# A Mamba, attention and FFN layer: units of 512 tokens interleaved, and both products of the selective scan on GpSimd

**Profile.** One profiled execution on the slowest core, in us unless ns is written; L12 is line 12 of the kernel. 1 busy time (PEld: TensorE's weight loads), 2 busy tenths in 40 slices (PEclk: granted clock), 3 DMA queues, 4 the chain that ended last, 5 costly groups with the idle time before them and its releaser, 6 DMA issues. The chain is left out here.

```text
span 610.7 us, 5936 instructions
## 1 busy us (share of the span) xinstructions
PE 448.1 (73%) x1770; PEld 161.9 (27%) x1780; DVE 461.8 (76%) x506; ACT 279.9 (46%) x431; POOL 179.9 (29%) x98
## 2 busy tenths in 40 slices
PE   4875566666666878989978676666576677989886
PEld 1321111111111344333633111111110123434335
DVE  5799978998994576755277997899999747866624
ACT  4475333333334634773829623333332254476573
POOL 3015546556642100000000444566555311000010
PEclk9987887786768889999999877767777979999999
DMA  6000000000000000001010000000000000000000
GB/s 221 0 1 2 0 0 1 1 0 1 0 1 0 1 1 1 2 0 36 0 39 0 1 1 0 0 1 0 0 1 1 1 0 1 1 2 1 2 34 34
DMA packets 1763, 5.89 MB, mean 10 GB/s; under 512 B 320, under 2 KB 320, under 8 KB 1600
## 3 DMA queue, kind: packets, MB, share of 16 engines
q1 hardware_dynamic: 1728, 5.47, 2.4%
HBM read 4.42 MB, written 1.05 MB: 9 GB/s over the span
## 5 line engine op out<-in xcount | busy, mean ns | idle before, releaser
L308 POOL TENSOR_TENSOR hc_sb<-state_sb,crep_sb 128x1024 f32<-128x1024 f32 x64 | 150.3, 2349 | 123.8 <-DVE state_sb L753 113.5
L1080 PE MATMUL ps<-hc_sb,c_sb 128*32 128x512 f32 x256 | 89.0, 782 | 82.5 <-POOL hc_sb L308 70.9
L441 ACT ACTIVATE ps<-ps,nega_sb 128x512 f32<-128x512 f32 x112 | 74.1, 662 | 153.1 <-DVE state_sb L753 145.0
L719 DVE TENSOR_TENSOR drive_sb<-ps,brep_sb 128x1024 f32<-128x1024 f32 x64 | 78.1, 1222 | 18.7 <-PE ps L1005 17.2
L753 DVE TENSOR_TENSOR_SCAN state_sb<-ps,state_sb,drive_sb 128x512 f32<-128x512 f32 x64 | 78.7, 1266 | 0.0
L810 DVE TENSOR_REDUCE negmax_sb<-ps 128x1 f32<-128x128 f32 (+7 forms) x64 | 45.8, 752 | 21.0 <-PE ps L1112 20.7
L1005 PE MATMUL ps<-du_sb,c_sb 128*128 128x512 f32 x64 | 52.6, 967 | 8.9 <-DVE drive_sb L719 8.9
L753 DVE TENSOR_TENSOR_SCAN state_sb<-ps,drive_sb 128x512 f32<-128x512 f32 x48 | 55.8, 1204 | 0.0
L500 ACT ACTIVATE brep_sb<-ps 128x512 f32<-128x512 f32 (+3 forms) x96 | 41.4, 494 | 31.1 <-PE ps L1149 28.0
L319 POOL TENSOR_TENSOR delta_sb<-delta_sb,b_sb 128x512 f32<-128x512 f32 x4 | 4.2, 1040 | 165.5 <-DVE delta_sb L882 165.5
L1080 PEld LDWEIGHTS ps<-hc_sb,c_sb 128*32 128x32 f32 x256 | 10.4, 121 | 144.8 <-POOL hc_sb L308 116.7
(11 more groups left out here) (160 smaller groups left out, 715.1 us busy)
## 6 DMA issues: line engine op xcount, KB each, us to landing
x_sb<-x SPq DMA_DIRECT2D x3, 512.0 KB, 3.5
w_sb<-wts SPq DMA_DIRECT2D x1, 1365.0 KB, 8.6
out<-decay_sb SPq DMA_DIRECT2D x4, 256.0 KB, 2.2
c_sb<-cst SPq DMA_DIRECT2D x1, 593.0 KB, 5.6
decay_sb<-convw SPq DMA_DIRECT2D x1, 512.0 KB, 6.7
w_sb<-wts SPq DMA_DIRECT2D x1, 314.5 KB, 6.0
b_sb<-b SPq DMA_DIRECT2D x1, 0.5 KB, 6.0
```

Source lines behind the costliest of these rows:

```text
L308: nc.gpsimd.tensor_tensor(hc_sb[:, slot:slot + 2, :], state_sb[:, st:st + 2, :], twice(crep_sb[:, c, ng, :]), ALU.mult).then_inc(S["hc_rea ...
L441: nc.scalar.activation(decay_tile(i), bank(s), ACT.Exp, scale=nega_sb[:, col:col + 1]).then_inc(S["decay_ready"], 1)
L719: nc.vector.tensor_tensor(drive_sb[:, slot:slot + 2, :], banks(DU_BANK, 2), twice(brep_sb[:, c, ng, :]), ALU.mult).then_inc(S["drive_ready ...
L1080: mm(bank(4 + c, rows=slice(32 * j, 32 * j + 32)), C("sum"), hc_sb[:, i % NHC, :], start=(ng == 0), stop=(ng == NG - 1)).then_inc(S["hc_su ...
```

**Old kernel.**

| | before |
|---|---|
| measured, median of 3 | 612.89 us |
| the profiled execution, its own time | 612.54 us |
| its span in the trace | 610.7 us |
| TensorE busy (matmuls) | 448.1 us |
| VectorE busy | 461.8 us |
| ScalarE busy | 279.9 us |
| GpSimd busy | 179.9 us |
| granted TensorE clock, mean | 0.861 of full speed |

**Task.**

```python
def step(h, inp):                        # d_inner = 256 channels, 16 states each
    x_t, d_t, B_t, C_t = inp
    dA = jnp.exp(d_t[:, :, None] * A)
    h = dA * h + d_t[:, :, None] * B_t[:, None, :] * x_t[:, :, None]
    y_t = jnp.sum(h * C_t[:, None, :], axis=-1)
    return (h, y_t)
...
h = mamba_block(x, ...)   # rmsnorm, in_proj, conv of 4 taps, silu, softplus(delta), scan, gate, out_proj, residual
return attention_block(h, ...)   # rmsnorm, softmax attention, o_proj, residual, rmsnorm, silu-gated FFN, residual
...
x = _layernorm(x + attn_ref(x))
x = _layernorm(x + ffn_ref(x))           # ffn_ref: w1, b1, GELU, w2, b2
```

**Patch.** The loop over batches is gone. There are four units of 512 tokens (two a batch), and every engine has one straight list in which the scan of a unit stands among the prologue of the next and the attention and FFN of the one before. Attention buffers and PSUM banks are held once for all units. Delta, delta times x, B and C are stored to DRAM and loaded back with each row repeated, in place of the selection matmuls. The drive product moves from VectorE to GpSimd, now with both operands in SBUF; the decay has two PSUM banks in place of six SBUF tiles and, later, two banks. The D skip is a matmul with a diagonal that begins the sum over the states, which takes four tiles at a time. The attention scores are float32 matmuls over 32 rows in place of the bf16 parts, and a unit's keys are scored in blocks of 512.

The core of the diff (setup, prologue and FFN functions, and most of the five lists, are left out):

```diff
-        NDEC, NDRV, NST, NHC = 6, 4, 12, 4
...
+        NREP, NDRV, NST, NHC = 4, 6, 8, 8
...
+            def load_delta(u, h, j):
+                sp.wait_ge(delta_kept[h], 16 * (u + 1))
+                if 2 * u + h > 0:
+                    sp.wait_ge(S["decay_ready"], TILES * u + 16 * h - NREP + j + 1)
+                sp.dma_start(drep_sb[:, j, :], delta_d[u, h, 32 * j:32 * j + 32, :]
+                             .rearrange("d (a t) -> d a t", a=1).to_broadcast([32, NS, CT])).then_inc(drep_loaded[j], 16)
...
-                for k in range(32):
-                    _, c, ng, _ = scan_tile(2 * k)
-                    pool.wait_ge(S["state_ready"], count("state_ready", 2 * k + 2))
...
-                    nc.gpsimd.tensor_tensor(hc_sb[:, slot:slot + 2, :], state_sb[:, st:st + 2, :],
-                                            twice(crep_sb[:, c, ng, :]), ALU.mult).then_inc(S["hc_ready"], 1)
...
+            def drive(u, m):
+                j, g = 2 * m % 4, m // 2 % NG
+                if g == 0:
+                    for i in (j, j + 1):
+                        pool.wait_ge(durep_loaded[i], 16 * (2 * u + m // 8 + 1))
+                if m < 8 and m % 2 == 0:
+                    pool.wait_ge(brep_loaded[g], 16 * (u + 1))
+                k = TILES // 2 * u + m
+                if k >= NDRV // 2:
+                    pool.wait_ge(S["state_ready"], 2 * k - NDRV + 2)
+                slot = 2 * k % NDRV
+                nc.gpsimd.tensor_tensor(drive_sb[:, slot:slot + 2, :], durep_sb[:, j:j + 2, :],
+                                        twice(brep_sb[:, g, :]), ALU.mult).then_inc(S["drive_ready"], 1)
+
+            def hc(u, m):
...
+                nc.gpsimd.tensor_tensor(hc_sb[:, slot:slot + 2, :], state_sb[:, slot:slot + 2, :],
+                                        twice(crep_sb[:, g, :]), ALU.mult).then_inc(S["hc_ready"], 1)
...
+            for n in range(0, 3):
+                drive(0, n)
+            for n in range(0, 3):
+                hc(0, n)
+            for n in range(3, 6):
+                drive(0, n)
...
+            def decay(u, t):
...
+                k = TILES * u + t
+                if k >= 2:
+                    act.wait_ge(S["state_ready"], k - 1)
+                col = (4 * h + j) * NG + g
+                nc.scalar.activation(bank(k % 2), drep_sb[:, j, :], ACT.Exp,
+                                     scale=nega_sb[:, col:col + 1]).then_inc(S["decay_ready"], 1)
...
+            def scan(u, t):
+                k = TILES * u + t
+                dve.wait_ge(S["decay_ready"], k + 1)
+                if k % 2 == 0:
+                    dve.wait_ge(S["drive_ready"], k // 2 + 1)
...
+                nc.vector.tensor_tensor_scan(state_sb[:, k % NST, :], bank(k % 2), drive_sb[:, k % NDRV, :], first,
+                                             ALU.mult, ALU.add).then_inc(S["state_ready"], 1)
...
-                def drive(k):
...
-                    nc.vector.tensor_tensor(drive_sb[:, slot:slot + 2, :], banks(DU_BANK, 2),
-                                            twice(brep_sb[:, c, ng, :]), ALU.mult).then_inc(S["drive_ready"], 1)
...
+            for n in range(25, 32):
+                scan(3, n)
+            weigh(2, 0)
+            gate_y(3, 1)
+            weigh(2, 1)
+            add_attention(2)
+            q_normalise(2, 1)
+            for n in range(0, 3):
+                gate_silu(2, n)
+            add_residuals(2)
+            first_norm(2)
+            out_stats(2)
+            out_norm(2)
+            add_mamba(3)
+            q_normalise(3, 0)
+            store_v(3)
+            for n in range(0, 32):
+                row_max(3, n)
...
+                    last = mm(bank(3 + h, 0, keys), q_of(u, h, 128 * i, 128 * i + 128), k_of(h, k * CT, k * CT + keys),
+                              start=True, stop=(k < u % NC))
...
+            mlp_out(2)
+            out_proj(3)
+            q_meansq(3, 0)
+            qk(3)
+            values(3)
+            for n in range(0, 31, 2):
+                scores(3, n)
```

More of the change, by code:

```diff
@@ new lines, in _ @@
+            for n in range(12, 15):
+                drive(0, n)
+            for n in range(12, 15):
+                hc(0, n)
+            drive(0, 15)
+            drive(1, 0)
+            tail(2)
+            drive(1, 1)
+            hc(0, 15)
+            hc(1, 0)
+            hc(1, 1)
+            for n in range(2, 5):
+                drive(1, n)
+            hc(1, 2)
+            hc(1, 3)
+            drive(1, 5)
+            hc(1, 4)
+            drive(1, 6)
+            drive(1, 7)
+            hc(1, 5)
@@ new lines, in _ @@
+            drive(1, 8)
+            max_parts(0)
+            hc(1, 6)
+            drive(1, 9)
+            for n in range(7, 10):
+                hc(1, n)
+            for n in range(10, 13):
+                drive(1, n)
+            hc(1, 10)
+            drive(1, 13)
+            hc(1, 11)
+            drive(1, 14)
+            for n in range(12, 15):
+                hc(1, n)
+            drive(1, 15)
+            drive(2, 0)
+            drive(2, 1)
+            hc(1, 15)
+            hc(2, 0)
@@ new lines, in _ @@
+            drive(2, 2)
+            drive(2, 3)
+            hc(2, 1)
+            drive(2, 4)
+            hc(2, 2)
+            hc(2, 3)
+            drive(2, 5)
+            hc(2, 4)
+            drive(2, 6)
+            hc(2, 5)
+            drive(2, 7)
+            hc(2, 6)
+            drive(2, 8)
+            hc(2, 7)
+            drive(2, 9)
+            drive(2, 10)
+            hc(2, 8)
+            drive(2, 11)
+            max_parts(1)
+            hc(2, 9)
+            drive(2, 12)
@@ L323, in _ @@
+            for n in range(6, 9):
+                hc(3, n)
+            for n in range(9, 12):
+                drive(3, n)
+            hc(3, 9)
+            hc(3, 10)
+            drive(3, 12)
+            hc(3, 11)
+            drive(3, 13)
+            drive(3, 14)
+            max_parts(2)
+            for n in range(12, 15):
+                hc(3, n)
+            drive(3, 15)
+            hc(3, 15)
+            max_parts(3)
         @block.scalar
         def _(act):
-            act.wait_ge(setup_pool, 1)
@@ new lines, in _ @@
+            exp_abs(0, 0)
+            exp_abs(0, 1)
+            bc_copy(0)
+            log_tables()
+            log1p(0, 0)
+            log1p(0, 1)
+            exp_tables()
+            z_tanh(0, 0)
+            z_tanh(0, 1)
+            p_square(1)
+            decay(0, 0)
+            decay(0, 1)
+            log_tables()
+            p_rstd(1)
+            for n in range(2, 6):
+                decay(0, n)
+            keep_last(0, 0)
+            decay(0, 6)
+            exp_tables()
@@ new lines, in _ @@
+            exp_abs(1, 1)
+            decay(0, 15)
+            log_tables()
+            log1p(1, 0)
+            decay(0, 16)
+            decay(0, 17)
+            keep_last(0, 3)
+            log1p(1, 1)
+            p_square(2)
+            decay(0, 18)
+            decay(0, 19)
+            p_rstd(2)
+            decay(0, 20)
+            decay(0, 21)
+            keep_last(0, 4)
+            for n in range(22, 26):
+                decay(0, n)
+            keep_last(0, 5)
+            for n in range(26, 30):
+                decay(0, n)
@@ new lines, in _ @@
+            keep_last(0, 6)
+            decay(0, 30)
+            decay(0, 31)
+            exp_tables()
+            x_tanh(2, 0)
+            decay(1, 0)
+            decay(1, 1)
+            keep_last(0, 7)
+            for n in range(2, 5):
+                decay(1, n)
+            x_tanh(2, 1)
+            decay(1, 5)
+            q_square(0, 0)
+            dt_abs(2, 0)
+            dt_abs(2, 1)
+            dt_relu(2, 0)
+            dt_relu(2, 1)
+            decay(1, 6)
+            decay(1, 7)
@@ new lines, in _ @@
+            bc_copy(2)
+            log_tables()
+            q_rstd(0, 0)
+            decay(1, 8)
+            decay(1, 9)
+            exp_tables()
+            z_tanh(2, 0)
+            store_qk(0)
+            decay(1, 10)
+            decay(1, 11)
+            z_tanh(2, 1)
+            exp_abs(2, 0)
+            decay(1, 12)
+            exp_abs(2, 1)
+            log_tables()
+            log1p(2, 0)
+            decay(1, 13)
+            log1p(2, 1)
+            p_square(3)
+            decay(1, 14)
@@ new lines, in _ @@
+            decay(1, 15)
+            store_maxrow(0)
+            decay(1, 16)
+            decay(1, 17)
+            probs(0, 0)
+            probs(0, 1)
+            decay(1, 18)
+            probs(0, 2)
+            probs(0, 3)
+            decay(1, 19)
+            decay(1, 20)
+            probs(0, 4)
+            probs(0, 5)
+            decay(1, 21)
+            for n in range(6, 10):
+                probs(0, n)
+            inverse_sum(0, 0)
+            probs(0, 10)
+            probs(0, 11)
@@ new lines, in _ @@
+            p_rstd(3)
+            decay(1, 22)
+            probs(0, 12)
+            probs(0, 13)
```

(435 more changed lines are left out.)

2112 lines of the change are left out of this document (1058 added, 1054 removed).

**Estimate beforehand.** GpSimd was expected to set the pace of the interleaved part: 46 us to the first product + 301 of products + 40 of GpSimd idle + 170 after the last product = 557 us, range 505 to 610.

**After the run.** Change in run time: +7.9%.

The kernel after the change takes 660.7 us (median of 4 runs, 657.44 to 663.22) against 613.11 us: 1.079 times as long, 95% interval 1.0735 to 1.0848. The forecast was 557 us. The profiled execution took 661.48 us, its span is 659.7 us.

What follows compares the result with a forecast made beforehand.

Steps and rivals of the forecast that it cites:

- what moves to GpSimd: Interleaved part: GpSimd takes all 128 drive and C products at 2.35 us each, 301 us, starting near 46 us.
- 40 us of idle time on GpSimd: Interleaved part: 40 us added for GpSimd idling, as four engines follow fixed orders with mutual waits and two decay banks.
- 170 us after the last product: Unhidden end after GpSimd's last product: 45 us for unit 2's rest plus 125 us for unit 3 alone.
- The rest of unit 2, put at 45 us: After the last product, before unit 3's output projection: some of unit 2's probabilities, its FFN and MLP, 45 us.
- unit 3 alone, put at 125: The kernel's end: unit 3 with attention over 1,024 keys and float32 scores, put at 125 us.
- The price that it named: Unit 3's attention scores: a float32 matmul of 512 columns costs two instructions of 666 ns.
- The rival of the forecast: Interleaved part: fixed orders mesh badly, GpSimd busy only 70%, 646 us in all; slower than before given chance 0.10.
- its 430 us: Interleaved part if the fixed orders mesh badly: 430 us, in the sum 46 + 430 + 170 = 646 us.

**Why the prediction was wrong: attention in float32 at half clock.**

**The main cause.** The change was slower, 660.7 against 613.1 us, because it made attention's scores float32 matmuls over 32 rows, and TensorE was granted half its clock (0.50, 1.2 GHz) through most of attention. The second pass of the last unit's attention (transposed scores, exponentials, weighted values), which nothing hides, took 67.4 us at 0.50, with TensorE busy 64.38 of 68; before the change attention ran at 0.96 to 1.00. With just the addition of the row maxima turned from 32 to 128 rows, and the scores left alone, that pass had a clock of 0.85 and took 46.0 us, and the kernel was level with the one before (0.996 times, 0.9925 to 0.9995, by the five shortest of ten runs; the longest was 619.1 us). In that pass the clock went with the rows and not with the type: in bf16 over 32 rows it stayed at 0.50 (49.2 us), over 128 rows it ran at 0.93 to 1.00 in float32 (50.4 us) and at 0.95 in bf16 (33.5 us). The type set the work: a pair of scores over 32 rows took 1.87 us in float32 and 0.40 in bf16, both at half clock. With bf16 and 128 rows together the kernel took 569.2 us, 0.931 times before (0.9248 to 0.9371).

**Right: what moves to GpSimd.** The forecast said that the drive products would cost GpSimd 2.35 us each, 301 us for all 128 products, from 46 us on. They cost 304.5 us from 47.3 us on, 2.40 us each in the mean. The first part of the schedule holds; VectorE's busy time fell from 461.8 to 314.6 us. The gain shows in the whole time only once attention's matmuls cost less.

**Wrong: 40 us of idle time on GpSimd.** It was 93.6 us. 54.4 us of it are four waits during unit 1's attention: scans and sums of unit 2, and unit 3's delta, stand among it or behind it in the fixed lists of the other engines. The wait was foreseen as a risk but priced as small. Three of the four, 35.3 us, follow what attention costs. With float32 scores over all rows, at a clock of 0.95 in the first half of unit 1's second pass, the idle time was still 85 us; with bf16 scores over all rows, at 0.91 there, it was 60, so at a like clock the type is worth 25 us. With bf16 scores over 32 rows it was 56 us (one run, 588.4 us in all). With only the additions over 128 rows the three waits fell to 17.9 us, but the whole idle time only to 85: in the profiled run unit 0's first pass (scores and row maxima) fell to a clock of 0.50 and took 20.9 us, against 14.5 at 0.80 in the change. The fourth wait, for unit 3's first drive operand, stayed at 17.8 to 21.1 us in all five kernels.

**Wrong: 170 us after the last product.** It was 214.3 us. The order of the work there was foreseen. The rest of unit 2, put at 45 us, took 58.3 until unit 3's output projection began, and unit 3 alone, put at 125, took 156.0: 13.8 until its queries and keys were stored, 31.9 for its row maxima, 67.4 for its second pass and 43.0 for FFN and MLP. What failed is the clock, for which the forecast had no term. The price that it named, two instructions of 666 ns or 1.33 us for a float32 matmul, was not too low: a pair of scores took 1.87 us from start to start at half clock, 0.94 a score, and 0.96 us a pair at full clock in the same kernel. With the additions of the maxima over 128 rows, at the higher clock, the two parts took 47.3 and 132.5 us, 179.8 together; with scores in bf16 over 128 rows 42.4 and 111.0, 153.3 together. FFN and MLP took 41.4 to 44.2 us in all five kernels.

**The rival of the forecast.** It said that badly meshing lists could keep GpSimd at 70% and bring 646 us. The time comes near that, but partly by luck: the interleaved part was shorter than its 430 us (398.1) and the end longer than its 170 (214.3). GpSimd was in fact busy 304.5 of 398.1 us, 76%, and the mechanism took part, but largely as a follower: with cheaper attention in the same lists it reached 305.5 of 365.9 us, 83%. Of the 60 us of idle time left in that kernel the longest stall is the 17.8 us before unit 3's first drive product; no reordering was tried, so the lists' own share stays open.

**What stays open.** The two parts don't add up to separate prices. Full rows in float32 gave 626.3 us, a smaller gain than the raised clock alone would have given, because two heads of 32 rows run side by side and two of 128 rows don't (0.96 against 1.82 us a pair at full clock). And no run here shows what in the mix of matmuls lets the clock rise. In the change's own unit 1 it rose from 0.50 to 0.99 at about 334 us, behind weighted values and a sum over the states, both over 128 rows, with the scores unchanged; the same kinds had stood between the scores from 301 to 307 us without a rise.

**What to carry to other kernels.**

When a change gives TensorE matmuls of another shape or type, price them at both clock levels, and read the granted clock of the stretch and not the mean of the span: a TensorE that is busy all the time can still run at half speed. When work is moved to an idle engine, check first what the engine that carries the unhidden end will then be doing; here the move gained what was forecast, and a side change in attention spent it. An edit that raises the clock can lose much of the gain again if it ends matmuls' running side by side, so compare the time of a pair and not of one instruction.

**What the runs showed of the hardware.**

- TensorE busy 64.38 of 68 us, while its scores and additions covered 32 rows, had a granted clock of 0.50 throughout; with the additions over 128 rows the same pass had 0.85. The Trainium skill, "TensorE: Matmul & The Clock Gate", section "Part 1", says that the clock is set by how busy TensorE has been. By that rule this stretch should have had the full clock; it did not, and the measurement decides.
- Float32 matmuls of two heads on different 32 rows run side by side: at full clock 0.96 us a pair, 1.82 us over 128 rows.
- A float32 score of 32 rows at half clock and one of 128 rows at full clock cost the same, 1.87 and 1.82 us a pair.
- A float32 score was two instructions but cost over four times a bf16 one of the same rows at the same clock: 1.87 against 0.40 us a pair over 32 rows at half clock.
- GpSimd's products took up to 2.82 us, 2.40 in the mean, where 2.36 was the most before. The slow ones stand beside VectorE's additions and products of two SBUF tiles, and these are slowed too: one that takes 0.68 us while GpSimd is idle took 2.82 beside three products of 2.76 us each. Both engines, after the change:

```profile
31.27 0.68 DVE L1085 TENSOR_TENSOR rl_sb<-rl_sb,lb_sb 128x512 f32<-128x512 f32 x1
...
92.52 8.29 POOL L387 TENSOR_TENSOR drive_sb<-durep_sb,brep_sb 128x1024 f32<-128x1024 f32 x3
95.80 2.82 DVE L1085 TENSOR_TENSOR rl_sb<-rl_sb,lb_sb 128x512 f32<-128x512 f32 x1
```
